# A three-block attention chain on eight cores: query and key halves with a bank each, the last output by tiles, operands laid out in DRAM as in SBUF, two fp32r parts in two more projections, and other orders

## The edit

- Q and K of each block become two steps each (Q0, Q1, K0, K1), one per half of the features, with a bank of its own each, and each with semaphores of its own.
- The turn of C's output, its projection and the last addition go by tile (oT0, oT1, AO0, AO1), and the output is stored in four pieces in place of two.
- C.Q and C.AO run in two fp32r parts; the weights C_q and C_o are split on ScalarE and VectorE or GpSimd, and VectorE makes the low part of the activations.
- Weights, tokens, context and masks are laid out in DRAM as they lie in SBUF, one contiguous row per partition; the mask of A and the gate are columns of the constants.
- All four lists, the banks and the dummy matmuls (26 in place of 35) are others. High and low parts of the context are steps of their own on ScalarE, VectorE and GpSimd; VectorE adds some of A's offsets.

```diff
-        B.T0.1 B.oT.0 B.T2.1 B.AO.0 B.T1.1 B.T3.1 B.O0.1 B.O1.1 C.V.0 B.oT.1 M.zT.0 C.K.0 C.K.1 B.AO.1 M.H1.0 M.H0.0
...
-        M.Y2.1 C.S0.0 M.Y3.1 C.V.1 C.S1.0 C.xT.1 C.T0.0 C.Q.1 C.T1.0 C.S1.1 C.T2.0 C.S0.1 C.T3.0 C.O0.0 C.O1.0
-        C.T2.1 C.T3.1 C.T1.1 C.O1.1 C.T0.1 C.oT.0 C.O0.1 C.AO.0 C.oT.1 C.AO.1
+        A.T2.1 A.T0.1 A.T1.1 A.O1.1 A.O0.1 B.zT.0 A.oT.1 C.cT.1 B.Q0.0 A.AO.1 B.Q1.0 C.cT.0 C.K0.1 C.V.1 B.S0.0
+        C.K1.1 B.S1.0 B.zT.1 C.K0.0 C.K1.0 B.Q0.1 B.Q1.1 C.V.0 B.T0.0 B.T1.0 B.S1.1 B.S0.1 B.T2.0 B.T3.0 B.O0.0
...
+        C.T3.1 C.O1.0 C.T2.1 C.oT0.0 C.T1.1 C.O1.1 C.O0.1 C.oT1.1 C.AO0.0 C.oT1.0 C.oT0.1 C.AO1.1 C.AO1.0 C.AO0.1
-WARM = {("A.zT", 0): 12, ("A.Q", 0): 3, ("A.O1", 0): 2, ("B.Q", 1): 4, ("B.T1", 0): 3,
-        ("B.O1", 0): 3, ("B.T2", 1): 3, ("C.S1", 1): 3, ("C.AO", 1): 2}
+WARM = {("A.zT", 0): 12, ("A.Q0", 0): 3, ("B.oT", 0): 3, ("B.AO", 1): 3, ("C.S0", 1): 3, ("C.T0", 1): 2}
+PARTED = ["M.zT", "C.xT", "C.oT0", "C.oT1"]
+PARTED_WEIGHTS = ["B_kv", "C_k", "C_v", "M_1", "C_q", "C_o"]
+STORES = "1.1 0.0 1.0 0.1"
...
-                sp.dma_start(raw[name], d["w_" + name].rearrange("(k p) c -> p k c", p=P)).then_inc(w_in[name], 16)
+                    sp.dma_start(raw[n].rearrange("p k c -> p (k c)"), d["w_" + n]).then_inc(w_in[n], 16)
...
-            for u in range(U):
-                sp.wait_ge(tokens[u], 4)
-                sp.dma_start(y_d[u], x_out["C"][u][:, :, :]).then_inc(stored, 16)
-            sp.wait_ge(stored, 16 * U)
+            for piece in STORES.split():
+                t, u = map(int, piece.split("."))
+                sp.wait_ge(final[u][t], 1)
+                sp.dma_start(y_d[u][:, t, :], x_out["C"][u][:, t, :]).then_inc(stored, 16)
+            sp.wait_ge(stored, 16 * U * T)
...
             def feature_major(name, u):
-                src, w, col = FEATURE[name]
+                src, w, col, rows_of = FEATURE[name]
                 parts = operand_parts(src, w, u)
                 b = claim(name, u)
-                for m in range(2):
+                for m in range(rows_of):
...
             def scores(a, t, u):
-                pe.wait_ge(q_ready[u], ATT.index(a) + 1)
-                pe.wait_ge(k_ready[a][u], 1)
+                for m in range(KC):
+                    pe.wait_ge(q_ready[m][u], ATT.index(a) + 1)
+                    pe.wait_ge(k_ready[a][m][u], 1)
...
+            def low_output(name, u):
+                if name[0] == "C":
+                    dve.wait_ge(turned_last[u][int(name[-1])], 1)
...
+                if name[0] == "C":
+                    last = nc.vector.tensor_tensor(lo, src, hi.bitcast(F32), ALU.subtract)
...
+            def last_tokens(t, u):
+                b = wait_full(dve, f"C.AO{t}", u)
+                nc.vector.tensor_tensor(x_out["C"][u][:, t, :], b[:, 0:H], x_of["C"][u][:, t, :], ALU.add).then_inc(final[u][t], 1)
```

More of the change, by code:

```diff
@@ L157, in build @@
         brow = sb("brow", [P, 3, H])
-        gate = sb("gate", [P, 1])
         gate_t = sb("gate_t", [P, 1])
@@ L212, in build @@
         ln_step = {s: sems(f"ln_step_{s}") for s in LN}
[L214 to L221, removed]
+        x_ready, x_turned, x_high, x_low, c_turned, cop_high, cop_low = (
+            sems(n) for n in ("x_ready", "x_turned", "x_high", "x_low", "c_turned", "cop_high", "cop_low"))
+        q_ready = [sems(f"q_ready{m}_") for m in range(KC)]
+        k_ready = {a: [sems(f"k_ready{m}_{a}") for m in range(KC)] for a in ATT}
+        v_ready = {a: sems(f"v_ready_{a}") for a in ATT}
+        piece_step, exped = ([sems(f"{n}{u}_", R) for u in range(U)] for n in ("piece_step", "exped"))
+        out_step = [sems(f"out_step{u}_", T) for u in range(U)]
         gelued = [sems(f"gelued{u}_", GELU) for u in range(U)]
         tokens, xb_done = sems("tokens"), sems("xb_done")
+        turned_last, final = ([sems(f"{n}{u}_", T) for u in range(U)] for n in ("turned_last", "final"))
         offA = sem("offA")
@@ L251, in wait_full, with reached, scaled @@
             return banks[:, HOME[use, u], :]
+        def reached(a, step):
+            return PIECE.index((a, step)) + 1
+        def scaled(a):
+            return 2 * ATT.index(a) + SCALED
         def read_done(use, u):
             a, kind = use[0], use[2:]
[L256 to L259, removed]
-            if use == "C.cT":
[L261 to L265, removed]
+            if use[:-1] == "C.oT":
+                return turned_last[u][int(use[-1])], 2 if use in PARTED else 1
+            if use in PARTED:
+                return (x_turned[u], PARTED.index(use) + 1) if kind == "zT" else (x_low[u], PARTED.index(use) + 1)
+            if use in PLAIN:
+                return x_ready[u], PLAIN.index(use) + 1
+            if use == "C.cT":
+                return c_turned[u], 1
+            if kind[0] == "Q":
+                return q_ready[int(kind[1])][u], ATT.index(a) + 1
+            if kind[0] == "K":
+                return k_ready[a][int(kind[1])][u], 1
+            if a == "C" and kind[:2] == "AO":
+                return final[u][int(kind[2])], 1
             if kind == "V":
@@ L271, in read_done @@
                 return (tokens[u], 3) if kind[0] == "y" else (gelued[u][int(kind[1])], 1)
-            done = {"s": masked, "T": exped, "O": normed}[kind[0]]
-            return done[u][int(kind[1])], ATT.index(a) + 1
-        FEATURE = {"A.Q": ("A.zT", "A_q", 0), "A.K": ("A.zT", "A_k", 0), "B.Q": ("B.zT", "B_q", 0),
-                   "B.K": ("B.cT", "B_kv", 0), "C.Q": ("C.xT", "C_q", 0), "C.K": ("C.cT", "C_k", 0),
-                   **{f"M.H{m}": ("M.zT", "M_1", m * 2 * P) for m in range(GELU)}}
@@ L278, in build @@
-        TOKEN = {"A.V": ("A.zT", "A_v", 0), "B.V": ("B.cT", "B_kv", H), "C.V": ("C.cT", "C_v", 0),
-                 "A.AO": ("A.oT", "A_o", 0), "B.AO": ("B.oT", "B_o", 0), "C.AO": ("C.oT", "C_o", 0)}
+            n = int(kind[1])
+            if kind[0] == "s":
+                return piece_step[u][n], reached(a, "masked")
+            return (exped[u][n], ATT.index(a) + 1) if kind[0] == "T" else (out_step[u][n], scaled(a))
+        FEATURE = {**{f"{name}{m}": (src, w, m * P, 1) for m in range(KC) for name, src, w in (
+                       ("A.Q", "A.zT", "A_q"), ("A.K", "A.zT", "A_k"), ("B.Q", "B.zT", "B_q"),
+                       ("B.K", "B.cT", "B_kv"), ("C.Q", "C.xT", "C_q"), ("C.K", "C.cT", "C_k"))},
+                   **{f"M.H{m}": ("M.zT", "M_1", m * 2 * P, 2) for m in range(GELU)}}
@@ L304, in _ @@
-            weights("A_k")
+            weights("A_q", "A_k")
+            tokens_in(1)
             weights("A_v")
-            tokens_in(1)
-            for hp in range(2):
-                mask = d["mask_1x1xSxS2_fc1"].rearrange("o q s k -> (o s) q k")
-                rest(maskA[hp * S:(hp + 1) * S, :, :], mask.broadcast_to([S, TILE, S]))
-            rest(gate[:, :], d["L1_xattn_gate"].rearrange("(o c) -> o c", o=1).broadcast_to([P, 1]))
-            rest(brow[:, :, :].rearrange("p v c -> p (v c)"), d["rows"].broadcast_to([P, 3 * H]))
@@ L393, in token_major @@
                 b = claim(name, u)
-                for t in range(T):
+                for t in [int(name[-1])] if name[-1] in "01" else range(T):
+                    to = 0 if name[-1] in "01" else t * H
                     n = 0
@@ L454, in values, with turn_out @@
                 filled(last, f"{a}.O{t}", u)
-            def turn_out(a, u):
-                for t in range(T):
-                    pe.wait_ge(normed[u][t], ATT.index(a) + 1)
-                b = claim(a + ".oT", u)
-                for n in range(UB):
-                    last = nc.tensor.transpose(b[:, n * P:(n + 1) * P], o[u][:, n].rearrange("p m f -> p (m f)"), ident[:, :])
-                filled(last, a + ".oT", u)
+            def turn_out(name, u):
+                a = name[0]
+                ts = [int(name[-1])] if name[-1] in "01" else range(T)
+                for t in ts:
+                    pe.wait_ge(out_step[u][t], scaled(a))
+                b = claim(name, u)
+                for n, b2 in enumerate(t * TILE + i for t in ts for i in range(TILE)):
+                    last = nc.tensor.transpose(b[:, n * P:(n + 1) * P], o[u][:, b2].rearrange("p m f -> p (m f)"), ident[:, :])
+                filled(last, name, u)
             def keep_warm(step, u):
@@ L482, in _ @@
                     token_major(step, u)
-                elif kind == "oT":
-                    turn_out(a, u)
+                elif kind[:2] == "oT":
+                    turn_out(step, u)
                 elif a in ATT and kind[0] == "S":
@@ L545, in queries @@
                     else:
-                        for m in range(KC):
-                            last = nc.scalar.activation(q2[u][:, m, :, e, :], q_all[:, m], ACT.Identity,
-                                                        bias=qbias[:, "AB".index(a), e, m:m + 1],
-                                                        scale=qscale[:, e:e + 1])
-                last.then_inc(q_ready[u], 1)
```

(158 more changed lines are left out.)

409 lines of the change are left out of this document (241 added, 168 removed).

## The computation

```python
def layernorm(x, s, b): return (x - mean(x)) * rsqrt(var(x) + 1e-5) * s + b
def attention(q, k, v, mask):                 # A and B
    scores = einsum('bhqd,bhkd->bhqk', q, k) / sqrt(16)
    scores = scores * mask - 10000.0 * (1.0 - mask)
    return einsum('bhqk,bhkd->bhqd', softmax(scores), v)

# A: self-attention
q, k, v = split(layernorm(x, ln1) @ w_qkv + b_qkv, 3)
x = x + attention(q, k, v, ltor_mask) @ w_ao + b_ao
# B: cross-attention on the context
q = layernorm(x, ln2) @ w_q + b_q
k, v = split(ctx @ w_kv + b_kv, 2)
x = x + attention(q, k, v, cross_mask) @ w_co + b_co
# M: MLP with 1024 hidden features
x = x + gelu_tanh(layernorm(x, ln3) @ w1 + b1) @ w2 + b2
# C: gated cross-attention, context normalised, masked keys at -inf
a = layernorm(ctx, gamma, beta)
q, k, v = x @ Wq.T, a @ Wk.T, a @ Wv.T
x = x + tanh(gate) * (softmax(where(mask, q k' / 4, -inf)) v @ Wo.T)
```

## Where the time went without the edit

| | before |
|---|---|
| median of 3 runs | 144.39 us |
| profiled execution's own time, its span | 143.85 us, 142.0 us |
| TensorE busy | 126.5 us (89%), 1155 matmuls |
| VectorE busy | 89.6 us (63%) |
| ScalarE, GpSimd busy | 66.4 us (47%), 62.6 us (44%) |
| chain that ended last | PE 44%, POOL 17%, DVE 13%, issue 12%, DMA 6% |
| DMA packets | 8589, 8.40 MB, of which 7936 under 2 KB |
| dummy matmuls | 35, 12.0 us busy |

### One profiled run, no edit

One profiled execution on the slowest core, in us unless ns is written; L12 is line 12 of the kernel. 1 busy time (PEld: TensorE's weight loads), 2 busy tenths in 40 slices (PEclk: granted clock), 3 DMA queues, 4 the chain that ended last, 5 costly groups with the idle time before them and its releaser, 6 DMA issues.

```text
span 142.0 us, 2941 instructions; the slowest of 8 cores (140.4 to 142.0 us)
## 1 busy us (share of the span) xinstructions
PE 126.5 (89%) x1155; PEld 105.6 (74%) x1155; DVE 89.6 (63%) x186; ACT 66.4 (47%) x124; POOL 62.6 (44%) x71
## 2 busy tenths in 40 slices
PE   6839969998669999998988999999999999999990
PEld 2226758886449998867757999999989897697760
DVE  0822869988899999798999954230020099199411
ACT  4011595977613575935343196424404508534310
POOL 7822709999997549396952404100000001350000
PEclk9986999889996899999999999999999999999999
DMA  3768994795000000000000000000000000000022
GB/s 103 200 173 226 303 249 135 245 354 177 12 0 5 0 7 0 0 0 5 0 0 0 5 0 5 0 0 0 5 0 0 0 2 5 0 0 5 0 74 74
DMA packets 8589, 8.40 MB, mean 59 GB/s; under 512 B 2176, under 2 KB 7936, under 8 KB 8576
## 3 DMA queue, kind: packets, MB, share of 16 engines
q1 hardware_dynamic: 8576, 8.22, 19.1%
HBM read 7.69 MB, written 0.52 MB: 58 GB/s over the span
## 4 chain that ended last, share of the span: by engine, by line
PE 44%; POOL 17%; DVE 13%; issue 12%; DMA 6%; SPq 3%; ACT 3%; POOLq 0%
PE banks L383 13%; POOL prob L853 11%; PE banks L412 10%; PE banks L398 7%; DMA brow<-in_rows 6%; PE banks L450 4%; PE banks L437 3%; PE banks L427 3%; POOL prob L859 3%; DVE ctx_lo L658 3%; POOL x_and_bias L842 2%; PE banks L461 2%; DVE stats L741 1%; DVE rmax L696 1%; PE banks L357 1%
## 5 line engine op out<-in xcount | busy, mean ns | idle before, releaser
L859 POOL TENSOR_TENSOR prob<-prob,rmax 128x512 f32<-128x512 f32 x10 | 11.6, 1175 | 35.9 <-DVE rmax L696 35.9
L583 ACT ACTIVATE prob<-banks 128x512 f32<-128x512 f32 x24 | 13.7, 597 | 18.0 <-PE banks L437 18.0
L696 DVE TENSOR_REDUCE rmax<-prob 128x8 f32<-128x512 f32 x24 | 16.1, 679 | 2.5 <-POOL prob L853 2.4
L437 PE MATMUL banks<-consts,prob 128*128 128x128 f32 x96 | 14.5, 284 | 2.6 <-POOL prob L859 2.2
L437 PEld LDWEIGHTS banks<-consts,prob 128*128 128x128 f32 x96 | 10.6, 142 | 5.8 <-POOL prob L859 2.8
L412 PE MATMUL banks<-w_M,prob 128*128 128x256 f32 x64 | 14.7, 381 | 0.0
L469 PE MATMUL banks<-blank 128*128 128x512 bf16 x35 | 12.0, 482 | 1.4 <-POOL half L814 1.4
L412 PEld LDWEIGHTS banks<-w_M,prob 128*128 128x128 f32 x64 | 11.9, 190 | 1.6
L853 POOL TENSOR_TENSOR prob<-prob,maskB_off 128x512 f32<-128x512 f32 x8 | 11.3, 1440 | 3.6 <-DVE prob L687 3.6
L853 POOL TENSOR_TENSOR prob<-prob,maskA_off 128x512 f32<-128x512 f32 x8 | 10.8, 1383 | 4.1 <-DVE prob L687 4.1
L687 DVE TENSOR_TENSOR prob<-banks,maskC_off 128x512 f32<-128x512 f32 x8 | 5.2, 684 | 11.0 <-PE banks L427 11.0
(11 more groups left out here) (127 smaller groups left out, 281.5 us busy)
## 6 DMA issues: line engine op xcount, KB each, us to landing
w_M<-in_w_M SPq DMA_DIRECT2D x2, 1024.0 KB, 13.2
tok_even<-in_x SPq DMA_DIRECT2D x2, 256.0 KB, 5.3
ctx_feat<-in_ctx_features SPq DMA_DIRECT2D x2, 256.0 KB, 10.9
w_B_kv<-in_w_B_kv SPq DMA_DIRECT2D x1, 512.0 KB, 11.8
z_ctx<-in_ctx SPq DMA_DIRECT2D x2, 256.0 KB, 7.6
out<-tok_even SPq DMA_DIRECT2D x2, 256.0 KB, 2.2
brow<-in_rows SPq DMA_DIRECT2D x1, 384.0 KB, 9.1
w_A_q<-in_w_A_q SPq DMA_DIRECT2D x1, 256.0 KB, 5.4
```

Of the source, the lines that this page charges most:

```text
L437: last = nc.tensor.transpose(b[:, n * P:(n + 1) * P], prob[u][:, r, n, :], ident[:, :])
L583: nc.scalar.activation(prob[u][:, r, :, :].rearrange("p n k -> p (n k)"), b, ACT.Exp).then_inc(exped[u][r], 1)
L696: nc.vector.tensor_reduce(rmax[u][:, r, :], by_row(u, r), AX.X, ALU.max).then_inc(maxed[u][r], 1)
L859: nc.gpsimd.tensor_tensor(p3, p3, rmax[u][:, r, :].unsqueeze(2).broadcast_to([P, BL * TILE, S]), ALU.subtract).then_inc(shifted[u][r], 1)
```

## Forecast, written ahead of the run

The prediction took VectorE and GpSimd, TensorE close behind, as the bound up to about 72 us, then TensorE alone to about 135 us. Sum: 144.39 - 1.1 - 2.2 - 1.7 - 0.6 = 138.8 us, range 136.3 to 142.3.

## Timing with the edit

Faster: a run takes 5.2% less time than it did.

The kernel after takes 136.9 us (136.86 to 137.51, 4 runs) against 144.37 us before; the ratio is 0.948, 95% interval 0.944 to 0.952, so 7.5 us less. The profiled execution took 137.51 us with a span of 135.7 us.

What follows compares the result with a forecast made beforehand.

Steps and rivals of the forecast that it cites:

- The new order: C's keys and values, 48 fp32r matmuls or 5.7 us, move from the all-TensorE stretch to before B's scores: 1.7 us gained.
- VectorE sets the pace and keeps its load: Middle stretches before B's score stage: work handed to GpSimd is replaced by offsets and weight parts, limiting the gain to 1.7 us.
- The query projection in two fp32r parts: C's query projection: twelve fp32r matmuls at 1.41 us replace 8 fp32 at 1.98 us, 1.1 us less for both units.
- The tail by tiles: End of C: copy, low part, last projection and addition for a single tile take 1.95 us instead of 3.3; tail gives 2.2 us.
- The start: TensorE's 2.78 us wait for first normalised tokens: longer DRAM rows, and mask and gate inside the constants, give 0.6 us.
- The way to slower: Middle: fewer dummies and denser VectorE waits halve the clock for some ten microseconds, giving 145.5 us; chance of slower 0.06.

## Afterwards

### Why the prediction was right about the side and the size, and where its terms were not

The time, 136.9 us, lies inside the range given, 1.9 us under the 138.8 us forecast. The side and the mechanism were right: TensorE work moved from the stretch that TensorE alone sets to the front. That the sum came so near is in part luck, as two of its four terms were wrong in opposite ways: one was 3.0 to 3.4 us too small, one 1.1 us or more too large.

The main cause of the 7.5 us is the move of the projections of C's keys and values, 48 fp32r matmuls or 5.7 us, out of the stretch behind B's attention, where TensorE alone sets the time, to between 54.9 and 65.5 us, where it had idle time and dummy matmuls. With these steps alone put back, the span (always the median over the cores with a granted clock of 0.95 or more) rose from 134.55 us (134.95 us in the later runs) to 139.65 us. Without them the part ahead of the MLP was only 0.8 to 1.5 us shorter.

- **The new order, 1.7 us: this is the term that was mis-sized.** The step that failed was "VectorE sets the pace and keeps its load", from which a gain of a third of the 5.7 us was taken. VectorE's load was about kept (45.1 of the 50 us from 22 to 72 us in a full-clock core of the kernel after, 16.10 + 18.83 + 11.02 = 45.95 us before; the slowest core after, at a clock of 0.88 in a part of it, shows 14.38 + 17.46 + 10.86 = 42.70 us), but a stage whose pace another engine sets was just where TensorE's work was nearly free, as it fitted into the gaps. 4.80 us idle from 22 to 72 us shrank to 2.05 us, and twelve dummy matmuls fewer, 2.6 us at 0.65 us for three, gave most of the rest. With the old dummies put back the span rose by 2.8 us. The move gave 4.7 to 5.1 us.
- **The query projection in two fp32r parts, 1.1 us: nothing arrives.** With query and output projections in fp32 again the span was 134.2 to 134.3 us, not longer than 134.55 to 134.95. Two things failed. The forecast set a short piece of the chain, 1.98 us for 8 recorded fp32 matmuls, against a long series of the fp32r kind. Like against like, in a running series 8 cost 1.72 us (two pieces of 0.86) and 12 of the fp32r kind 1.40 us (two of 0.70), and as pieces by themselves 1.92 and 1.61 us: 0.3 us less and not 0.57. And splitting the two weights delays the front: the parts give 0.9 us behind the MLP's first turn, but the whole span does not gain them, so as much is lost ahead of it. The forecast had named these parts as work of VectorE and put no cost to them.
- **The tail by tiles, 2.2 us: right in size.** With turn back, projection, addition and store by whole units again it was 2.45 us more. Of it the trace shows the 1.46 us in which TensorE waits for a whole unit's parts and a shorter last addition (0.42 for 0.69 us). The rest, some 0.7 us, was not taken apart. The forecast had a last projection of one tile, 0.7 us; the trace has those of two tiles as the last piece, 1.66 us, and most of the gain is the wait that they fill.
- **The start, 0.6 us: not where it was expected, and its size in the new kernel is not shown.** The first tokens are turned at 9.17 us for 9.26 us. The new loads alone in the kernel before give 0.75 to 0.85 us by these medians and 0.3 us by the cores at a clock of 0.98 or more alone; there unit 1's normalisation no longer stands behind the offsets that waited for a load (11.13 for 14.96 us). In the new kernel they were not undone as a whole. The longer rows in DRAM play little part, if any: undone alone they change the median span by 0.3 us or less.
- **The way to slower, a clock that falls with fewer dummies,** did not come in the runs that give the result: the eight cores' mean granted clock there was 0.957 to 0.987 (before: 0.955 to 0.979). A lower clock did come when the same kernel ran again later. In 30 of its 48 cores the mean was 0.86 to 0.87, in one of them 1.00 up to 50 us and 0.81 from 60 us on, and the kernel took 148.15 us against 144.26 us for the kernel before on the same chip. That is neither the half clock of the forecast nor tied to the dummies alone: with the old ones put back 18 of 40 cores were low too. At full clock these dummies cost 2.8 us. So the gain of 7.5 us is that of executions in which no core was low.

By the medians of spans, 141.65 - 134.75 = 6.9 us are to be told: 4.7 to 5.1 from the move, 2.45 from the tail and -0.25 to -0.75 from the parts leave between -0.4 and 0.5 us for all else, nothing clear of the spread. The kernel with keys and values alone put back says the same: it has the new loads and the fewer dummies, and its span is only 141.65 - 139.65 = 2.0 us under that of the kernel before, less than the tail gives. So loads and dropped dummies are no further terms beside the move; they are in part what made room for it. How much of it each of them made, and what the halved steps of Q and K and the other new orders do, was not separated.

### What to carry to other kernels

Where stages have different limits, look for TensorE work that hangs on no late result and move it to a stage that another engine sets: here 5.7 us of it cost 0.8 to 1.5 us in the front and had cost 5.66 us where TensorE sets the end. Before more work goes into such a stage, take out what only filled its gaps, dummy matmuls first, and look at the granted clock of every core over several executions afterwards. Take the price of a matmul from the step between starts in a long series, and compare series with series, as a short piece of the chain comes out longer (1.92 to 1.98 us for 8 records that take 1.72 us in a series). And count the work of splitting operands where it is done.

### What the runs showed of the hardware

The trace records each plain fp32 matmul as two: a projection of one unit is 4 fp32 matmuls of the program and stands as x8 (12 of the fp32r kind stand as x12, and 4 transposes as x4). One fp32 matmul of 256 columns therefore takes 1.73 / 4 = 432 ns in a series, and one with fp32r operands 8.40 / 72 = 117 ns, 3.7 times less. Three fp32r products in place of one fp32 product thus save only a fifth of TensorE's time (1.40 for 1.73 us), a margin so thin that what the splitting of two weights costs in the front ate it.

The Trainium skill, FP8 and Floating Point Precision, TensorE Precision Notes, has true fp32 going through the array in four passes; the 3.7 measured is near that. The Trainium skill, TensorE: Matmul & The Clock Gate, Back-to-back issue gap, gives 262 cycles as the isolated gap between two matmuls of 256 columns at 2.4 GHz, by estimate 109 ns; the trace has 117 ns in the series of 72 with fp32r operands, at a granted clock of 1.00, the 2.4 GHz level.

Cores of one die can differ in clock within one execution. In the profiled execution of the kernel after on the second chip cores 4 and 5 had mean granted clocks of 0.856 and 0.870 and spans of 145.5 and 145.1 us, cores 6 and 7 of the same die 0.987 and 0.973 and 133.8 and 135.4 us.

Not expected either: halving the packets (8189 to 4189) at the same 8.40 MB changed the median span by 0.3 us or less, whatever it did to single loads.
